# Choosing the expert in two VectorE operations instead of one, with the step's last weighted add behind them

## The edit

The one-hot's first part, "is this logit the maximum, times a falling number so that ties go to the first", was one operation on the difference `dd`. It becomes a comparison of the logits with their maximum and a product. The last pair of adds moves from `beside(9)`, behind the subtraction, to `beside(10)`, behind the product. The exponentials are written over `dd` and no longer to a buffer of their own.

```diff
-    SLOT = (0, 1, 2, 4, 5, 6, 8, 9)
+    SLOT = (0, 1, 2, 4, 5, 6, 8, 10)
...
-        ex = sb("ex", [P, U, NT, E])
...
                 v.tensor_tensor(dt, lt, spread(mt, E), ALU.subtract).then_inc(s["d"], 1)
-                beside(9)
                 finished(v, s["side"], (i - 1) * NT * U * EB - 1)
                 v.wait_ge(s["d"], i + 1)
-                v.scalar_tensor_tensor(out=ht, in0=dt, scalar=0.0, in1=first, op0=ALU.is_equal,
-                                       op1=ALU.mult).then_inc(s["rank"], 1)
+                v.tensor_tensor(ht, lt, spread(mt, E), ALU.is_equal).then_inc(s["eq"], 1)
+                beside(9)
+                v.wait_ge(s["eq"], i + 1)
+                v.tensor_tensor(ht, ht, first, ALU.mult).then_inc(s["rank"], 1)
                 beside(10)
                 v.wait_ge(s["rank"], i + 1)
                 v.tensor_reduce(mt, ht, AX.X, ALU.max).then_inc(s["best"], 1)
                 v.wait_ge(s["ex"], i + 1)
-                v.tensor_reduce(wt, xt, AX.X, ALU.add).then_inc(s["sum"], 1)
+                v.tensor_reduce(wt, dt, AX.X, ALU.add).then_inc(s["sum"], 1)
...
                 act.wait_ge(s["d"], i + 1)
-                finished(act, s["sum"], i - 1)
-                act.activation(ex[:, :, :, :], dd[:, :, :, :], ACT.Exp).then_inc(s["ex"], 1)
+                act.activation(dd[:, :, :, :], dd[:, :, :, :], ACT.Exp).then_inc(s["ex"], 1)
```

More of the change, by code:

```diff
@@ L921, in moe0_phase @@
     BIAS_AT = 4
-    SLOT = (0, 1, 2, 4, 5, 6, 8, 9)
+    SLOT = (0, 1, 2, 4, 5, 6, 8, 10)
     with ExitStack() as ctx:
-        s = semaphores(nc, ctx, name, "zero tick stats mv vareps rstd nm shift r rt rT lg lgb mx d rank best hot sum ex w ws wst "
+        s = semaphores(nc, ctx, name, "zero tick stats mv vareps rstd nm shift r rt rT lg lgb mx d eq rank best hot sum ex w ws wst "
                                       "wsT bias bx acc all side ptick part added")
@@ L1027, in prepare @@
                 ht = tiles(hot[:, par])
-                lt, dt, xt = tiles(lg[:, :, :, :]), tiles(dd[:, :, :, :]), tiles(ex[:, :, :, :])
-                mt, wt = tiles(mx[:, :, :]), tiles(w[:, :, :])
+                lt, dt, mt, wt = tiles(lg[:, :, :, :]), tiles(dd[:, :, :, :]), tiles(mx[:, :, :]), tiles(w[:, :, :])
                 beside(0)
```

## The program it belongs to

```python
logits = xt @ router_w.T + router_b          # 8 experts
probs = softmax(logits, axis=-1)
idx = argmax(logits, axis=-1)
w = take_along_axis(probs, idx[:, None], axis=1)[:, 0]
y_all = einsum('td,efd->tef', xt, expert_w) + expert_b
y = take_along_axis(y_all, idx[:, None, None], axis=1)[:, 0]
out = y * w[:, None]
```

## Where the time went without the edit

| what | before |
|---|---|
| median of 3 runs | 2123.03 us (2113.36 to 2126.6) |
| the profiled execution: time, span | 2123.03 us, 2121.3 us |
| busy share PE, DVE, ACT, POOL | 84%, 63%, 52%, 53% |
| subtraction L1049 in the first call, min/median/max of 8 | 192/862/875 ns |
| rank L1053 in the first call, min/median/max of 8 | 181/1004/1006 ns |
| last start of an add L1095, first call and second call | 613.9 us, 985.9 us |

### One profiled run, no edit

One profiled execution on the slowest core, in us unless ns is written; L12 is line 12 of the kernel. 1 busy time (PEld: TensorE's weight loads), 2 busy tenths in 40 slices (PEclk: granted clock), 3 DMA queues, 4 the chain that ended last, 5 costly groups with the idle time before them and its releaser, 6 DMA issues. The chain is left out here.

```text
span 2121.3 us, 42810 instructions
## 1 busy us (share of the span) xinstructions
PE 1772.1 (84%) x14502; PEld 1218.2 (57%) x14502; DVE 1330.1 (63%) x3888; ACT 1106.9 (52%) x2558; POOL 1118.7 (53%) x1939
## 2 busy tenths in 40 slices
PE   3989999976977878697899887999678888889994
PEld 2668888865533333353555554899534444449884
DVE  3478888845854555375787873544387887735444
ACT  2356666653645767654466654433246665644331
POOL 3146656543454555346566666355266663722475
PEclk9999999998988999898899987999768986859997
DMA  6672000000010000000000001467100000114665
GB/s 144 100 225 85 1 1 1 1 1 0 1 40 11 2 1 1 2 1 1 2 2 2 2 23 37 134 196 199 52 13 12 14 6 1 37 44 140 174 174 151
DMA packets 102401, 107.90 MB, mean 51 GB/s; under 512 B 14314, under 2 KB 81627, under 8 KB 101692
## 3 DMA queue, kind: packets, MB, share of 16 engines
q1 hardware_dynamic: 93548, 87.43, 15.7%
q0 software_dynamic: 8640, 17.74, 2.6%
HBM read 73.86 MB, written 36.44 MB: 52 GB/s over the span
## 5 line engine op out<-in xcount | busy, mean ns | idle before, releaser
L2133 ACT ACTIVATE a2prob<-PS 128x512 f32<-128x512 f32 x256 | 144.2, 599 | 103.1 <-PE PS L1878 102.9
L1628 DVE TENSOR_REDUCE a2mx<-PS 128x4 f32<-128x1024 f32 x128 | 155.6, 1217 | 38.8 <-PE PS L1854 38.2
L2133 ACT ACTIVATE a1prob<-PS 128x384 f32<-128x384 f32 x256 | 116.5, 491 | 78.0 <-PE PS L1878 76.5
L2136 ACT ACTIVATE a0prob<-PS 128x1024 f32<-128x1024 f32 x128 | 127.4, 1028 | 51.0 <-PE PS L1878 50.7
L1628 DVE TENSOR_REDUCE a1mx<-PS 128x6 f32<-128x768 f32 x128 | 121.8, 952 | 49.4 <-PE PS L1861 48.3
L1449 POOL TENSOR_SCALAR_AFFINE_SELECT a1prob<-a1prob 128x256 f32<-128x256 f32 x256 | 97.7, 410 | 71.8 <-ACT a1prob L2133 71.0
L2661 POOL DMA_INDIRECT gy<-rows_out,pos x64 | 61.3, 958 | 67.2 <-DMA rows_out<-m1byo 19.8
L82 PE MATMUL PS<-identb,parts 128*128 128x128 bf16 x1024 | 81.5, 229 | 16.6 <-DVE parts L1643 8.5
L2807 PE MATMUL PS<-m1bxT,m1bwr 128*128 128x256 f32 x360 | 88.1, 388 | 6.2 <-issue 4.7
L2818 PE MATMUL PS<-k_W2e,m1bhid 128*128 x736 | 90.9, 277 | 0.6 <-DVE m1byo L2705 0.6
L2818 PE MATMUL PS<-k_W2e,m1ahid 128*128 x736 | 90.4, 276 | 0.6 <-DVE m1ayo L2705 0.6
(11 more groups left out here) (537 smaller groups left out, 5155.8 us busy)
## 6 DMA issues: line engine op xcount, KB each, us to landing
m1awr<-expert_rows SPq DMA_DIRECT2D x45, 322.0 KB
m1bwr<-expert_rows SPq DMA_DIRECT2D x45, 322.0 KB
cv_im<-turned SPq DMA_DIRECT2D x48, 129.0 KB, 4.4
rows_in<-la_blank SPq DMA_DIRECT2D x46, 128.0 KB, 2.2
rows_out<-m1ayo SPq DMA_DIRECT2D x46, 128.0 KB, 1.8
m1axin<-rows_in SPq DMA_DIRECT2D x43, 128.0 KB
rows_marked<-in_blank_rows SPq DMA_DIRECT2D x23, 130.0 KB, 2.6
m1bxin<-rows_marked SPq DMA_DIRECT2D x23, 130.0 KB
```

What stands on the lines that cost most here:

```text
L1628: v.tensor_reduce(mx[:, 2 * j:2 * j + 2, :], bank[:, :, 0:SEG * seg_len].rearrange("p h (s n) -> p h s n", n=seg_len), AX.X, ALU.max).then ...
L2133: act.activation(prob[:, h % RING, 0:n_prob], SB[(b * NH + h) % NSB][:, 0:n_prob], ACT.Exp, scale=scale).then_inc(s["exp"], 1)
L2136: act.activation(prob[:, h % RING:h % RING + EXPS, :], PS[:, h % NSB:h % NSB + EXPS, :], ACT.Exp, scale=scale).then_inc(s["exp"], EXPS)
```

## Forecast, written ahead of the run

Expert steps were taken as a closed chain through ScalarE, VectorE and TensorE, which hardly rests. Per phase, 7.3 us from five stretched steps plus 0.8 from two unhindered gave 8, 16 for both: 2139 us, range 2126 to 2148.

## Measured

The kernel now needs 0.89% more time.

The changed kernel takes 2137.46 us (median of 13 runs, 2120.41 to 2143.32), the kernel before 2116.94 us (median of 13, 2098.16 to 2126.6). The ratio is 1.0089, 95% interval 1.0066 to 1.0111: slower by 0.9%, some 19 us.

What follows compares the result with a forecast made beforehand.

Steps and rivals of the forecast that it cites:

- The comparison was to slip in ahead of GpSimd's add: VectorE, expert phase: the comparison follows the subtraction at about 551.76 and may precede GpSimd's add at 551.86.
- The pair was to start 1.45 us later: Expert phase: product held to 553.17, adds and TensorE's products 1.45 us later in 5 of 8 steps, 7.3 us a phase.
- Two unhindered steps were to lose 0.4 us each: Expert phase: two steps without the stretched rank lose about 0.4 us each, 0.8 us a phase.
- The strongest way to no loss: Shifted steps bring comparison and product into gaps of GpSimd's adds; losing products' waits too would give about 2118 us.
- The freed buffer of the exponentials: Exponentials no longer in their own buffer: gives nothing back, since nothing waited for it.

## Looking back

### Why the prediction was right

The prediction said 16 us more, 8 us for each of the two calls. Between the medians it was 20.5 us, by the ratio 19, and 19.0 in the traces of the two calls, 11.3 in the first and 7.8 in the second. Its absolute 2139 us lies so close to 2137.46 by luck in part: it was counted from 2123.03 us, the median of the first three runs of the kernel before, and 13 runs gave 2116.94.

The main cause is one collision. Small VectorE operations whose two inputs both lie in SBUF are held while GpSimd runs its 1.27 us adds. A reduction, which has one input, is not: under such an add it took 0.18 us with only the pair moved. The change put two such operations between the subtraction and the last pair of adds. The first slips in ahead of GpSimd's fourth add. The second, the product with the falling numbers, is held for that add: 1.14 us instead of 0.19. TensorE's next products need the pair, and their wait went from some 0.4 to 1.88 us. In the steps where this happens (the hindered steps, five a call), the distance from one subtraction to the next went from 10.76 to 12.03 us. With GpSimd's fourth add put off until that product was done, and nothing else altered, it fell to 11.08 us: 0.95 of the 1.27 us are the hold, the rest the longer way. The kernel was no longer clearly slower than before (ratio 1.0021, 0.9993 to 1.0049). Either half of the change alone, the pair moved or the operation split, left the step at 10.87 and 10.85 us.

Point by point:

- The comparison was to slip in ahead of GpSimd's add. It did in nine of the ten hindered steps of the changed kernel's execution, by 0.02 to 0.03 us. In the last one of the first call it missed the gap and was itself held for 0.97 us.
- The pair was to start 1.45 us later, and the whole chain to shift by as much. Behind the start of the subtraction the pair began 1.46 us later (0.78 to 2.24 us), and the wait grew by 1.46 us (0.42 to 1.88). But the hindered step grew by only 1.26 us (43.01 us for four steps in the second call before, 10.75 each; 48.06 us after, 12.02 each). The other 0.2 us came back right behind. Before, TensorE started its transposes of the finished one-hot 2.02 us behind the products, as soon as it was ready (936.53 and 936.59 us). After, the one-hot was ready long ahead, and they started 1.82 us behind the products (948.38 and 950.20 us). This term was sized a little too high.
- Two unhindered steps were to lose 0.4 us each. The second call shows 0.45 us for the one (9.88 to 10.33 us) and 0.56 us for the stretch behind the last subtraction (9.2 to 9.8 us). Its first step lost 0.25 us, which was not in the sum. The call lost 7.8 us where 8 were forecast, but a term too high and one too low evened out: the five hindered steps lost 6.5 us and not 7.3, the rest 1.3 us and not 0.8.
- The first call lost 11.3 us, and what was missing there is TensorE's clock, in two ways. Behind two of the 1.9 us waits the granted clock fell, to means of 0.65 and 0.72. Each of these steps took 13.7 instead of 12.0 us, with 0.4 us given back in the step behind: 2.5 us. When the same kernel was run again it happened once, for 1.1 us. And in the first step the clock rose from 1.2 GHz 2.8 us later than in the execution before, which made that step 1.4 us longer (1.6 us when it was run again).
- So of the 19.0 us in the traces some 15 are the hold with the longer way, 2.5 the clock behind the new waits, and 1.6 the clock in the two first steps. That a wait brings the fall was not tested by itself: it stands on three falls, all behind such waits, and none in the steady steps of the kernels with shorter ones. That the change delays the clock's rise is not shown at all: with only the pair moved, where the operations are those of the kernel before, the two first steps took 2.5 us more. What these parts are in the medians is not known, as only the profiled executions show steps.
- The strongest way to no loss was that the shifted steps bring both operations into gaps. At the usual clock they didn't shift against GpSimd, since GpSimd's adds start from the same chain: in the second call's hindered steps the subtraction took 0.85 to 0.87 us, in the last 1.15 us, and before the change 0.85 to 0.88 and 1.17 us. Only behind the two slow stretches did they shift: the subtraction took 0.46 and 0.25 us, and TensorE still waited 1.47 us.
- The freed buffer of the exponentials gave nothing, as was said: ScalarE's exponential started 0.03 to 0.04 us behind the subtraction both before and after.

The Trainium skill, "SBUF — State Buffer", section "SBUF: two separate sides", describes the hold: VectorE and GpSimd share a pair of ports, and whichever starts first, a VectorE operation with two SBUF inputs or a GpSimd operation that reads SBUF, has it for its whole length while the other blocks. By that rule, the trace agrees: the product (two SBUF inputs) ended 0.05 us behind GpSimd's add. With the split alone, a pair of adds that read PSUM and SBUF ran through under GpSimd's add in 0.60 us, its usual length. One detail differs: where the comparison was 0.03 us ahead, GpSimd's add took 1.29 us instead of 1.27, so it was hardly pushed back by an operation of 0.19 us.

### What to carry to other kernels

Where a short VectorE operation sometimes takes as long as GpSimd's next operation, look at the timeline for what ends with what: its cost is not its own length but the rest of the other engine's operation, and what matters is what stands behind it in the queue. Put the operation that the bottleneck engine waits for (here a pair of adds on PSUM, which isn't held) ahead of the ones that can be held, and let the held ones be those with slack. Two edits that are harmless alone can collide together, so the pair of them is to be costed on the timeline. A wait that moves the other engine's long operation by a few tenths of a microsecond can undo such a collision: here it took back 0.95 of the 1.27 us of a step, though the step stayed longer than before the change. And before a few microseconds between two traces are put down to a change, see at what clock TensorE ran the same products in both.

### What the runs showed that was not expected

- TensorE's granted clock fell to 1.2 GHz for part of a stretch after a wait of only 1.9 us (means of 0.65, 0.72 and 0.72), but in three steps only, of 17 with a wait of 1.86 us or more in the two executions of the changed kernel. The second call had five such waits of 1.86 to 2.17 us, all at full clock. What tells the cases apart stays open.
- At the start of the calls the clock rose from 1.2 to 2.4 GHz between 2.1 and 5.3 us behind the first subtraction, over the twelve calls of the six executions. The first step grew with it, from 10.03 to 11.61 us. What sets the moment was not tested.
- In the last hindered step of the first call the comparison started 0.47 us late in all four executions with the split choice (at 602.34 us in the changed kernel, 597.98 us with the split alone), and never in the second call. It costs about 1.4 us with the split alone (12.28 against 10.85 us). The cause was not looked into by a run.
- GpSimd's adds kept their length (1.26 to 1.32 us) whatever VectorE did; only VectorE's side was stretched.
